# The tail of a sandwich of state-space, attention and mixture layers: whole tiles in the last product, a shift on ScalarE and a joined last operation

### What is the reference?

```python
logits = x_n @ gate_w                                  # x_n is layernorm(x)
routing_weights, _ = top_k(logits, 2)
h = relu(x_n @ up_w) ** 2                              # 512 -> 1024
shared_out = h @ down_w                                # 1024 -> 512
routed_out = (x_n @ W_r) * sum(routing_weights)        # W_r = fc1 @ expert @ fc2, made once
y = layernorm(shared_out + routed_out) * gamma + beta
x = x + layernorm(y)
```

### Which lines change?

In batch 0 the fourth routed tile is done after the second up product. GpSimd adds batch 0's tiles to x after all its squares, and adds none of batch 1. The last product is done a tile at a time, and the last tile in two halves of 256 columns, in two banks, each with its own sum and statistics. ScalarE subtracts the mean times the inverse deviation from x (`shift_x`) for tiles 0 to 2, and one VectorE operation scales y and adds it to x. For the last tile VectorE subtracts the mean from y while ScalarE makes the inverse deviation. In the affine step the wait for the inverse deviation is placed after the first operation.

```diff
@@ TensorE
-                for t in range(NT):
+                for t in range(NT if b else NT - 1):
+                    routed(t)
...
+                def last_tile():
+                    tok = slice((NT - 1) * P, L)
+                    pe.wait_ge(ym_done, NT)
+                    for h in range(2):
+                        cols = slice(h * H // 2, (h + 1) * H // 2)
+                        for i in range(MI):
+                            for n, (v, w) in enumerate(halves(h2_high_of(1, i)[:, tok], h2_low_of(1, i)[:, tok],
+                                                              moe_w["down"][1][:, i, cols],
+                                                              moe_w["down"][2][:, i, cols])):
+                                last = pe.matmul(psum[:, NT - 1 + h, 0:H // 2], v, w, start=(i == 0 and n == 0),
+                                                 stop=(i == MI - 1 and n == 2))
+                        last.then_inc(last_half, 1)
...
+                    if b == 0 and i == 1:
+                        routed(NT - 1)
...
-                    moe_down_tile(0, 0, MI - 3)
-                    moe_down_tile(1, 0, MI - 3)
-                    moe_down_tile(0, MI - 2, MI - 1)
-                    moe_down_tile(1, MI - 2, MI - 1)
-                    moe_down_tile(2, 0, MI - 1)
-                    moe_down_tile(3, 0, MI - 1)
+                    for t in range(NT - 1):
+                        moe_down_tile(t, 0, MI - 1)
+                    last_tile()
@@ VectorE, moe_affine
+                    link(dve.scalar_tensor_tensor(y, y, mean_of(group, 0), gam[:], ALU.subtract, ALU.mult))
                     inv_std(group, 1)
-                    link(dve.scalar_tensor_tensor(y, y, mean_of(group, 0), gam[:], ALU.subtract, ALU.mult))
                     link(dve.scalar_tensor_tensor(y, y, rstd_of(group, 0), bet[:], ALU.mult, ALU.add))
@@ VectorE, the end
+            def last_sum():
...
+                for h in range(2):
+                    cols = slice(h * H // 2, (h + 1) * H // 2)
+                    dve.wait_ge(last_half, h + 1)
+                    link(dve.scalar_tensor_tensor(y[:, cols], y[:, cols], rw[:, 1, NT - 1:NT],
+                                                  psum[:, NT - 1 + h, 0:H // 2], ALU.mult, ALU.add))
+                    link(dve.bn_stats(bst[:, h, :], y[:, cols]))
+                dve.bn_aggr(mv[:, n, 0, :], bst[:, 0:2, :]).then_inc(stats_ready, 1)
...
+            def norm_add(t):
+                y, xt = rt[1][:, t, :], x[:, NT + t, :]
+                group = ("moeo", 1, t)
+                inv_std(group, 1)
+                dve.wait_ge(xs_done, t + 1)
+                dve.scalar_tensor_tensor(xt, y, rstd_of(group, 0), xt, ALU.mult, ALU.add).then_inc(x_last, 1)
+
+            def norm_add_last():
...
+                link(dve.tensor_scalar(y, y, mean_of(group, 0), None, ALU.subtract))
+                norm_add(t - 1)
+                inv_std(group, 1)
+                dve.scalar_tensor_tensor(xt, y, rstd_of(group, 0), xt, ALU.mult, ALU.add).then_inc(x_last, 1)
             for t in range(NT):
-                moe_sum(1, [t])
-                if t:
-                    moe_norm(1, [t - 1])
+                if t < NT - 1:
+                    moe_sum(1, [t])
+                else:
+                    last_sum()
+                if 0 < t < NT - 1:
+                    norm_add(t - 1)
                 moe_affine(1, [t])
-            add_last(NT - 2)
-            moe_norm(1, [NT - 1])
-            add_last(NT - 1)
+            norm_add_last()
@@ ScalarE
+                    if b == 0 and i == 1:
+                        take_routed(NT - 1)
...
+            def shift_x(t):
+                n = LN[("moeo", 1, t)]
+                act.wait_ge(std_ready, n + 1)
+                link(act.activation(std[:, n, 1:2], mv[:, n, 0, 0:1], ACT.Copy, scale=-1.0))
+                link(act.activation(std[:, n, 2:3], std[:, n, 1:2], ACT.Copy, scale=rstd[:, n, 0:1]))
+                act.activation(x[:, NT + t, :], x[:, NT + t, :], ACT.Identity, bias=std[:, n, 2:3])\
+                    .then_inc(xs_done, 1)
@@ GpSimd
-                    if b == 1 and 3 <= i < 3 + NT:
-                        add_out(0, [i - 3])
-            add_out(1, range(NT - 2))
+            add_out(0, range(NT))
```

More of the change, by code:

```diff
@@ L147, in pe_order @@
         items += [("lt", b), ("routed", b, 0), ("logits", b)]
-        items += [("routed", b, t) for t in range(1, NT)]
+        items += [("routed", b, t) for t in range(1, NT if b else NT - 1)]
         for i in range(MI):
             items += [("up", b, i)]
+            if b == 0 and i == 1:
+                items += [("routed", 0, NT - 1)]
             if b == 0 and i == 1:
@@ L399, in build @@
         ms_ready = sem("ms_ready")
+        last_half = sem("last_half")
+        xs_done = sem("xs_done")
         rep_done = sem("rep_done")
@@ L650, in _ @@
             for n in range(NB * NT):
-                if n < NB * NT - 2:
+                if n < NT:
                     sp_.wait_ge(x_done, n + 1)
                 else:
-                    sp_.wait_ge(x_last, n - NB * NT + 3)
+                    sp_.wait_ge(x_last, n - NT + 1)
                 sp_.dma_start(out[n * P:(n + 1) * P, :], x[:, n, :]).then_inc(x_stored, 16)
@@ L1001, in _, with routed @@
                 mw_ready(1, KH)
-                for t in range(NT):
+                def routed(t):
                     item = ("routed", b, t)
@@ L1592, in _ @@
                     moe_norm(0)
-            for t in range(NT):
-                moe_sum(1, [t])
-                if t:
-                    moe_norm(1, [t - 1])
-                moe_affine(1, [t])
[L1598 to L1601, removed]
-            add_last(NT - 2)
-            moe_norm(1, [NT - 1])
-            add_last(NT - 1)
+            def last_sum():
+                y = rt[1][:, NT - 1, :]
+                n = LN[("moei", 1, NT - 1)]
+                wait_taken(dve, ("routed", 1, NT - 1))
+                for h in range(2):
[5 more added lines that the diff above has]
+                dve.bn_aggr(mv[:, n, 0, :], bst[:, 0:2, :]).then_inc(stats_ready, 1)
+                dve.wait_ge(stats_ready, n + 1)
+            def norm_add(t):
[5 more added lines that the diff above has]
+            def norm_add_last():
+                t = NT - 1
+                y, xt = rt[1][:, t, :], x[:, NT + t, :]
+                group = ("moeo", 1, t)
+                link(dve.tensor_scalar(y, y, mean_of(group, 0), None, ALU.subtract))
+                norm_add(t - 1)
+                inv_std(group, 1)
+                dve.scalar_tensor_tensor(xt, y, rstd_of(group, 0), xt, ALU.mult, ALU.add).then_inc(x_last, 1)
+            for t in range(NT):
+                if t < NT - 1:
[4 more added lines that the diff above has]
+                    norm_add(t - 1)
+                moe_affine(1, [t])
+            norm_add_last()
         @block.scalar
@@ L2146, in _, with take_routed @@
                 act.copy(lt[0:NE, :], bank(("lt", b))[0:NE, :]).then_inc(taken_sem(("lt", b)), 1)
-                for t in range(NT):
+                def take_routed(t):
                     item = ("routed", b, t)
@@ L2150, in _ @@
                     act.copy(rt[b][:, t, :], bank(item)).then_inc(taken_sem(item), 1)
+                for t in range(NT):
+                    if b or t < NT - 1:
+                        take_routed(t)
                     if b == 0 and t == 0:
@@ L2179, in _ @@
                             root(("moeo", 0, t), 1)
+            def shift_x(t):
[5 more added lines that the diff above has]
+                    .then_inc(xs_done, 1)
             for t in range(NT):
-                for name in ("moei", "moeo"):
-                    root((name, 1, t), 1)
+                root(("moei", 1, t), 1)
+                root(("moeo", 1, t), 1)
+                if t < NT - 1:
+                    shift_x(t)
         @block.gpsimd
```

### What does the profiler show before the change?

How to read it: one execution, slowest core, us unless ns; L and a number is a source line. 1 busy time by engine, 2 the same in 40 slices (tenths; PEclk the granted TensorE clock), 3 DMA queues, 4 the chain that set the end, 5 groups by cost and what they waited for, 6 DMA issues and landing times. The chain is left out here.

```text
span 820.6 us, 8369 instructions
## 1 busy us (share of the span) xinstructions
PE 691.6 (84%) x2770; PEld 326.2 (40%) x2770; DVE 690.7 (84%) x694; ACT 462.8 (56%) x783; POOL 488.0 (59%) x258
## 2 busy tenths in 40 slices
PE   7979899988685978465648879999999999999993
PEld 6623333322121323111112224444445447787882
DVE  6789899999999999999999999997364656585668
ACT  5477768777655774957554445675334447233321
POOL 2429989999999999999999920300002014340251
PEclk9999989999788998666857879999999999999997
DMA  7443122335404623633136129970040030000011
GB/s 252 95 135 103 67 101 94 125 128 198 161 4 151 208 79 139 180 128 109 46 103 215 42 78 241 244 219 5 1 153 1 1 103 0 1 1 1 0 52 51
DMA packets 42001, 82.39 MB, mean 100 GB/s; under 512 B 6743, under 2 KB 10240, under 8 KB 41704
## 3 DMA queue, kind: packets, MB, share of 16 engines
q1 hardware_dynamic: 41960, 81.87, 31.3%
HBM read 70.65 MB, written 11.21 MB: 100 GB/s over the span
## 5 line engine op out<-in xcount | busy, mean ns | idle before, releaser
L2211 POOL TENSOR_TENSOR dbu<-rep_du,bc 128x1024 f32<-128x1024 f32 x127 | 296.5, 2359 | 4.3 <-DMA rep_du<-rep_scratch 2.3
L1748 ACT ACTIVATE psum<-rep_dt,aneg 128x512 f32<-128x512 f32 x256 | 166.1, 682 | 116.7 <-DVE hc L1162 99.4
L1151 DVE TENSOR_TENSOR_SCAN psum<-psum,dbu 128x1024 f32<-128x1024 f32 x89 | 203.5, 2286 | 6.6 <-ACT psum L1748 5.0
L925 PE MATMUL psum<-hc,stk 128*32 128x512 f32 x512 | 85.4, 744 | 67.0 <-POOL hc L2220 50.0
L1162 DVE TENSOR_TENSOR hc<-psum,bc 128x1024 f32<-128x1024 f32 x89 | 109.0, 1224 | 3.1
L2220 POOL TENSOR_TENSOR hc<-hc,bc 128x1024 f32<-128x1024 f32 x39 | 91.8, 2354 | 6.0 <-DVE hc L1151 6.0
L1151 DVE TENSOR_TENSOR_SCAN hc<-psum,dbu 128x1024 f32<-128x1024 f32 x39 | 89.0, 2281 | 2.1 <-POOL dbu L2211 1.3
L680 PE MATMUL psum<-xf_hi,gu_hi 128*128 128x512 f16 x176 | 66.8, 379 | 1.3 <-DVE gu_lo L1209 0.7
L680 PE MATMUL psum<-xf_lo,gu_hi 128*128 128x512 f16 x176 | 66.7, 379 | 0.0
L680 PE MATMUL psum<-xf_hi,gu_lo 128*128 128x512 f16 x176 | 66.7, 379 | 0.0
L680 PE MATMUL psum<-xT,w_g 128*128 128x512 f32 x120 | 61.0, 658 | 2.6 <-ACT rep_du L1893 2.6
(11 more groups left out here) (268 smaller groups left out, 1450.9 us busy)
## 6 DMA issues: line engine op xcount, KB each, us to landing
rep_dt<-rep_scratch SPq DMA_DIRECT2D x60, 256.0 KB, 3.4
rep_du<-rep_scratch SPq DMA_DIRECT2D x60, 256.0 KB, 4.2
cw<-c_scratch SPq DMA_DIRECT2D x11, 768.0 KB, 10.5
qw<-qgu_in SPq DMA_DIRECT2D x11, 512.0 KB, 5.8
bc<-bc_scratch SPq DMA_DIRECT2D x16, 256.0 KB, 4.9
rep_scratch<-du_t SPq DMA_DIRECT2D x14, 256.0 KB, 2.0
rep_scratch<-dt_t SPq DMA_DIRECT2D x14, 256.0 KB, 2.3
qw<-qd_in SPq DMA_DIRECT2D x11, 256.0 KB, 7.1
```

The costliest lines, as they stand in the source:

```text
L925: last = pe.matmul(y_rows(k), stk[:], hc[:, (i + k // 2) % HCS, k % 2, :], start=False, stop=(s == GN - 1))
L1151: dve.tensor_tensor_scan(h, a, dbu[:, i % DBS].rearrange("p e t -> p (e t)"), 0.0, ALU.mult, ALU.add)\
L1748: last = act.activation(psum[:, 2 * (i % 2) + e, :], rep_dt[:, cc % 2, k, :], ACT.Exp, scale=aneg[:, k, c, n:n + 1])
L2211: pool.tensor_tensor(dbu[:, i % DBS], rep_du[:, cc % 2, k:k + 2, :], bc[:, n, :].unsqueeze(1).broadcast_to([P, 2, L]), ALU.mult).then_inc( ...
```

### What were the times without the change?

| what | before |
|---|---|
| median time, us (lowest to highest) | 820.5 (820.09 to 820.9) |
| the profiled execution: time / span, us | 822.49 / 820.6 |
| TensorE busy, share of the span | 84% |
| VectorE busy | 84% |
| granted TensorE clock, mean | 0.904 |
| granted clock from 755 to 785 and from 795 to 807 us | 1.00 |
| granted clock from 715 to 718 us | 0.50 |
| VectorE from 794.9 to 818 us: sum L1540, one | 0.75 us |
| statistics L1091 and L1094, one each | 0.70 and 0.18 us |
| affine L1551 and L1552, mean of four | 0.75 and 1.20 us |
| shift and scale L1561, addition L1601, one each | 0.54 and 0.69 us |
| ScalarE L1621 and L1622 (deviation, inverse), one each | 0.29 and 0.20 us |
| last low half of batch 1 (L1530), start and duration | 792.20, 0.69 us |

### Faster or slower?

Run time stayed within half a per cent, down by 0.39%.

The changed kernel takes 817.95 us (median of 7, 816.96 to 819.05) against 820.5 us before (median of 7, 820.01 to 822.17): ratio 0.9961, 95% interval 0.9950 to 0.9971, or 3.2 us less. The forecast was 815.5 us with a range of 813.8 to 818.0.

What follows compares the result with a forecast made beforehand. TensorE was taken to bound the tail after the change. From 820.5 us, 4.5 us in the tail and 0.5 us for the moved fourth routed tile were subtracted, giving about 815.5 us, range 813.8 to 818.0.

Steps and rivals of the forecast that it cites:

- 4.5 in the tail: From the last product to VectorE's end: the end was to come at 813.4 instead of 817.9 us.
- without a gap: VectorE before the change: busy without a gap from 794.93 to 817.91 us, some 5.6 us per tile.
- TensorE was to bound the tail: Last product after the change: TensorE needs 5.45 us a tile, VectorE about 5.0, so TensorE sets the pace.
- GpSimd's four late additions: Batch 0's additions, now falling on tile 0 of the last product: may cost 1 to 1.5 us, taken up by slack.
- The last chunk was to be ready about 790.1 us: Last product: squares free of additions ready the last chunk about 790.1 us; tile 0 handed over near 790.9 to 791.3.
- two halves of 256 columns: Last tile: 48 matmuls, not held by loading above about 0.12 to 0.13 us each, ending near 807.8 us.
- The estimate of what follows, 5.5 us: Behind the halves: a half sum, statistics, affine steps, statistics, shift and two joined operations take 5.5 us, to 813.4.
- The fourth routed tile of batch 0: Moved behind the second up product, it fills TensorE's 0.88 us wait before 700.45 us; counted as 0.5 us.
- The granted clock might have fallen in the halves: Rival: after a wait for the last chunk, halves at 0.24 us end near 813.6, kernel about 821 us; slower given 0.06.

Runs made afterwards that it cites:

- six further kernels: The changed kernel with order, late additions, both, shift and joined operation, or halves undone, or two chunks of tile 1 moved ahead; ratios to before 0.9938 to 0.9993.

### Why was the prediction right in its direction and too large in its size?

Measured were 2.6 us by the medians and 3.2 us by the ratio; forecast were 5.0 us: 4.5 in the tail and 0.5 in batch 0. The tail is the time from the first matmul of the last product to the end of VectorE's last instruction. The traces show 3.02 us in the tail, 0.22 us behind it and 0.30 us in batch 0, 3.5 us in sum. The rest between 3.5 us and the measured gain is smaller than the scatter of the work in front: the seven executions of the changed kernel lie between 816.96 and 819.05 us. So it is luck, too, that the median of 817.95 us fell 0.05 us inside the forecast range of 813.8 to 818.0.

**The main cause of the gain.** Two parts of equal size that overlap. The first is that VectorE gets through its tiles sooner. With this part (and the halves) but the old order and the old place of the additions, the tail went from 32.70 to 30.94 us: 1.76 us. By the traces 0.64 us of it come from the place of one wait: before, VectorE stood 0.67 us for ScalarE's inverse deviation of tile 0 and then did both affine steps, and now it does the first of them meanwhile. Another 0.56 and 0.53 us come from two tiles beside which GpSimd adds no result to x any more; its additions had stretched an affine step of each from 0.75 to about 1.65 us. VectorE's own work on these tiles did not shrink: the joined operation takes 0.75 us where the shift and scale took 0.54, and VectorE waits 0.28 us for ScalarE's shifted x. It is the price for taking the addition off GpSimd, and the tile takes 5.16 instead of 5.7 us. Only from the last sum to the end does VectorE have less to do (6.18 instead of 6.69 us with the last tile done whole). The second part is that VectorE starts earlier, because whole tiles finish tile 0 at 7.2 instead of 9.7 us of the tail: with the order, the late additions, the halves and the later wait, but with VectorE's old operations and GpSimd's additions of batch 1, the tail was 30.95 us: 1.75 us. Both together give 3.02 us. No run puts back the place of the wait alone, or the shift without the joined operation; these shares are read from the traces.

**VectorE was said to work without a gap from its first tile to its end, before the change.** It did not: the kernel before has the wait of 0.67 us in tile 0. The forecast had no term for moving it, and in the old order that was worth 0.64 us.

**TensorE was to bound the tail, with 5.45 us a tile against VectorE's 5.0.** Right for the kernel as changed, as the waits of 0.64 and 0.56 us before tiles 1 and 2 show, but by less than thought. Once TensorE's own wait was filled, VectorE was the limit, at 799.65 - 794.49 = 5.16 us a tile, of which 0.28 us is the wait for ScalarE's shifted x. The forecast had no term for that. It had GpSimd's four late additions cost 1 to 1.5 us on tile 0, taken up by slack: they cost one affine step 0.67 us, and 0.64 us of slack were still left before tile 1.

**The last chunk was to be ready about 790.1 us, 4.9 us into the tail.** This is the step that failed. It was ready 6.1 us into the tail (789.77 - 783.65), and TensorE stood for 1.25 us in front of it. A square beside VectorE's norm of batch 0 and the low half behind it took 1.93 instead of 1.05 us, which set back every later chunk by 0.88 us, and the last low half took 1.10 instead of 0.69 us beside the first of GpSimd's additions: 1.3 us, the whole miss of this step and most of that of the tail (3.02 us for 4.5). That the neighbour is the cause of each stretch is read from the overlap; no run moved one of them alone. The forecast had counted the additions only where they fell on tile 0's affine step. With the first two chunks of tile 1 put in that gap the tail was 0.61 us shorter and the kernel took 816.39 us (ratio to before 0.9938, 0.9923 to 0.9952). With the additions put back between the squares TensorE waited 2.5 us and the tail was 31.22 us, 1.54 us longer and also longer than the 30.94 us of the old order with the same additions: the late additions are what makes whole tiles pay, even though they collide with the last low half.

That collision is what the Trainium skill describes on the page "SBUF — State Buffer", section "SBUF: two separate sides": VectorE and GpSimd share a pair of ports that one of them holds for a whole instruction, and VectorE needs it for two inputs in SBUF or in a two-port mode. The trace agrees: the affine step with both inputs in SBUF took 1.42 us beside the additions, while the sum of tile 0 at 790.82 us, beside the same additions and with one input in PSUM, took its usual 0.75 us.

**The last tile's two halves of 256 columns were to run at 0.12 to 0.13 us a matmul and end near 807.8.** The pace was right: (807.15 - 801.51) / 47 = 0.120 us, so 48 take 5.8 us against 5.45 for 24 whole ones. The estimate of what follows, 5.5 us, was right within 0.2 us (807.66 to 813.33). But the halves bring nothing: with the last tile done whole, the tail was 29.76 us against 29.68. VectorE is at tile 2 until 806.66, so the first half, done near 804.4, lies idle for 2.3 us, and the two half operations cost 0.48 and 0.43 us each where the whole ones cost 0.75 and 0.69.

The page "TensorE: Matmul & The Clock Gate", section "Back-to-back issue gap", of the Trainium skill has N / 2.4 + 2.5 ns for the gap of an isolated matmul, which makes an estimate of 109 ns for 256 columns; 120 ns were measured. Its figure for a sustained stream of 512 columns, about 131 ns, is not met: this stream, with a new weight for each matmul, runs at 227 ns at a granted clock of 1.00.

**The fourth routed tile of batch 0 was to fill a wait of 0.88 us of TensorE, counted as 0.5.** It gave 0.30 us, from the layer's first product to the end of that wait (20.53 and 20.23 us), and 0.26 to 0.30 us in the six further kernels that have it. TensorE still waited 0.57 us, no longer for the square but for VectorE, which reached the low half only at 699.77, behind its work on batch 1, the additions of the feed-forward layer's result and the statistics for attention; one of these additions took 1.41 instead of 0.69 us beside the square, which now came at 695.22 instead of 697.57 us.

**The granted clock might have fallen in the halves and made the kernel slower.** It did not fall in the last product (1.00 from 785 to 807 us, also right behind TensorE's wait of 1.25 us). It was 0.50 from 715 to 718 us in the profiled execution before and 1.00 in the one after, which makes 1.6 us of difference between the two spans. In one of the six further kernels, with the same work there as the changed one, it was 0.50 too.

### What carries over to other kernels?

When work moves off the engine that ends last, write down the next limit and the one behind it before summing: here TensorE's wait for a chain over three other engines came first, and VectorE, with its own wait for ScalarE, stood 0.6 us behind. Look for waits in a chain that seems to have no gap: moving one of 0.67 us took one line and gave 0.64 us in the old order. An addition moved "out of the way" of one engine has a new neighbour; look up what runs in the place it lands. Splitting a last product can pay only if its consumer is idle when the first part is done. And where the effects are 1 us in 820, compare the stretch that the change touches, since the work in front of it moved the start of the last product by 3.8 us between kernels in which it was identical or nearly so.

### What did the runs show of the hardware?

- A VectorE operation with one input tensor is stretched by GpSimd too, if it is a shift and scale: the one at 778.58 us of the kernel before took 1.26 instead of 0.54 us beside a square (778.51 to 779.56). Statistics operations, also of one input, kept their 0.69 us beside the additions, as the one at 791.60 us of the changed kernel did (additions from 787.94 to 793.41).
- The two small ScalarE operations for the bias took 0.20 and 0.29 us and the 128x512 shift 0.72 us: x is ready 1.9 us after the statistics of its tile (795.69 to 797.57 us), which is 0.28 us too late for a VectorE that does not wait for TensorE.
- Half the columns cost 0.48 of 0.75 us for a sum and 0.43 of 0.69 us for statistics: about 0.2 us of each of these two operations doesn't shrink.
- The stretch from batch 0's wait near 700 us to the last product took 83.07 to 83.13 us in six of eight kernels and 84.64 and 84.76 us in the two whose granted clock was 0.50 from 715 to 718 us: this spell at the lower level cost 1.5 to 1.7 us.
